# A tower of field pairs: multiplies ahead of tails, top layers dealt anew, and a new start of the first chunk

## What was changed

Six things change. In every chunk `take_tails` follows the multiply of its step where it stood before it (the turns of chunk 0 for blocks 1 and 2 excepted). The portions of the top layers per fourth step are dealt anew, the last layer's two matmuls go behind the last step, `z` keeps four tiles twice instead of three, and `y` lies in `h2`. Of the splits of `W` one is done before the first step and one behind each of the first 25 multiplies. The turns and spreads of blocks 1 and 2 move into steps 1 and 2 of chunk 0, with the halves of `t_ps` as banks for blocks 0 and 1, and the order of look-ups and id spreads before the first step is another. Two fields at a time are compared in `build_first`. The identity for the turns has a semaphore of its own, apart from `picks`, and the replication matrix shrinks from 1,024 columns to `REP` = 544. Products of chunk 0 are summed in bursts of two.

```diff
@@ -52,7 +52,7 @@
 RAW_RING = 8
-RAW_LEAD = 3
+RAW_LEAD = 4
 ZK = 8
@@ -63,10 +63,12 @@
 BURST = 4
+FIRST_BURST = 2
 E_RING = 4
...
 S_RING = 4
+REP = PER * P + EMB
 S_SLOT = [0, 1, 2, 3, 0, 1, 2, 0, 1, 3]
@@ -98,9 +100,9 @@
-SPLIT_START = 6
+SPLIT_START = 1
 SPLIT_AFTER = [0] * NG
-for g in (1, 3, 5, 6, 7, 8, 9, 9, 10, 11, 12, 13, 15, 16, 18, 19, 21, 23, 25, 28):
+for g in range(PIECES - SPLIT_START):
     SPLIT_AFTER[g] += 1
@@ -108,9 +110,12 @@
 TURN_STEP = {4: 2, 5: 6, 6: 12, 7: 20, 8: 28, 9: 36}
-FIRST_TURN_STEP = {3: 3, 4: 7, 5: 12, 6: 18, 7: 25, 8: 33, 9: 37}
-SPREAD_AFTER = {at + part + 1: (n, part) for n, at in {2: -1, **FIRST_TURN_STEP}.items() for part in range(2)}
+FIRST_TURN_STEP = {1: 1, 2: 2, 3: 3, 4: 7, 5: 12, 6: 18, 7: 25, 8: 33, 9: 37}
+SPREAD_AFTER = {at + part + 1: (n, part) for n, at in FIRST_TURN_STEP.items() if n > HOT for part in range(2)}
 NEXT_TURN_STEP = {0: 38, 1: 48, 2: 50, 3: 54}
+
+
+SPREAD_BESIDE = {FIRST_TURN_STEP[n]: n for n in range(1, HOT + 1)}
@@ -127,7 +132,7 @@
-Z_TWICE = 3
+Z_TWICE = 4
@@ -152,7 +157,8 @@
-MLP_PART = dealt(MLP_UNITS, zip(range(3, NG, 4), (4, 3, 4, 3, 4, 3, 4, 3, 2, 2, 2, 2, 2)))
+
+MLP_PART = dealt(MLP_UNITS, [*zip(range(3, 52, 4), (4, 3, 2, 4, 1, 3, 4, 3, 2, 2, 1, 3, 4)), (NG - 1, H2T)])
 LAST_PART = dealt(MLP_UNITS, zip(range(3, 28, 4), MLP_DEPTH))
...
@@ -215,8 +221,8 @@
-        rep = S[:, S_RING - 1, :, :].rearrange("p a b -> p (a b)").rearrange("p (a h m) -> p a h m", a=PER, h=2)
-        rep_raw = prod[:, PROD_RING - 1, :, :].rearrange("p a b -> p (a b)")
+        rep = S[:, S_RING - 1, :, :].rearrange("p a b -> p (a b)")[:, 0:REP]
+        rep_raw = prod[:, PROD_RING - 1, :, :].rearrange("p a b -> p (a b)")[:, 0:REP]
...
@@ -332,9 +339,9 @@
             sp.sem_inc(y_free, 1)
-            sp.dma_start(picks[:, :], t_pick).then_inc(consts_in, FULL)
+            sp.dma_start(picks[:, :], t_pick).then_inc(picks_in, FULL)
+            sp.dma_start(ident[:, :], t_ident).then_inc(ident_in, FULL)
             sp.dma_start(rep_raw, t_rep).then_inc(rep_in, FULL)
-            sp.dma_start(ident[:, :], t_ident).then_inc(consts_in, FULL)
             sp.wait_ge(qp_made, 2)
@@ -431,6 +438,11 @@
             def spread_ids(b, w, done):
+                if b > 0:
+                    if w == 0:
+                        pe.wait_ge(oh_built, b * PER)
+                    else:
+                        pe.wait_ge(ways_kept, b)
                 for r in range(b * PER * BT, (b + 1) * PER * BT):
@@ -438,15 +450,18 @@
             def spread_rows(n, part):
-                bank = z_ps if n < HOT else mlp_ps
+                bank = t_ps[:, 1, 2 * part:2 * part + 2, :].rearrange("p a b -> p (a b)") if n < HOT else mlp_ps
                 pe.wait_ge(tails, n + 1)
-                if n or part:
+                if n == 0:
+                    pe.wait_ge(rep_made, 1)
+                elif n < HOT:
+                    pe.wait_ge(s_made, 2 * (n - 1) + part + 1)
+                else:
                     pe.wait_ge(s_made, 2 * n + part)
-                else:
-                    pe.wait_ge(rep_made, 1)
                 for a in range(2):
                     for h in range(2):
-                        last = pe.matmul(bank[:, a * CHUNK:(a + 1) * CHUNK], rep[:, 2 * part + a, h, :], HL[:, n % HL_RING, h, :],
+                        at = (PER - 1 - 2 * part - a) * P + (1 - h) * EMB
+                        last = pe.matmul(bank[:, a * CHUNK:(a + 1) * CHUNK], rep[:, at:at + P], HL[:, n % HL_RING, h, :],
                                          start=(h == 0), stop=(h == 1))
@@ -486,6 +501,8 @@
                     pe.wait_ge(z_kept, done * (ZT - 1))
+                    if done > 1:
+                        pe.wait_ge(mlp_kept, (done - 1) * MLP_ITEMS)
                 if n == 0 and k == ZT - 1:
@@ -522,9 +539,15 @@
                         turn(c + ahead, n)
+                    if first and step in SPREAD_BESIDE and SPREAD_BESIDE[step] < HOT:
+                        for part in range(2):
+                            spread_rows(SPREAD_BESIDE[step], part)
                     if step in LOOK_UP_STEP and not last:
...
                     transform(c, step, par, first)
+                    if first and step in SPREAD_BESIDE and SPREAD_BESIDE[step] >= HOT:
+                        for part in range(2):
+                            spread_rows(SPREAD_BESIDE[step], part)
                     if first and step in SPREAD_AFTER:
@@ -536,11 +559,10 @@
                             sum_pairs(c - 1, g, False)
-                    if step % BURST == 1 and step > BURST:
-                        for g in range(step - BURST - 1, step - 1):
+                    burst = FIRST_BURST if first else BURST
+                    if step % burst == 1 and step > burst:
+                        for g in range(step - burst - 1, step - 1):
                             sum_pairs(c, g, first)
-                if not first and not last:
-                    pe.wait_ge(mlp_kept, c * MLP_ITEMS)
@@ -562,25 +584,25 @@
             pe.wait_ge(qp_made, 2)
-            for b in range(HOT):
-                if b > 0:
-                    pe.wait_ge(oh_built, b * PER)
-                spread_ids(b, 0, q_spread)
-                if b > 0:
-                    pe.wait_ge(ways_kept, b)
-                spread_ids(b, 1, way_spread)
-                if b > 0:
-                    pe.wait_ge(consts_in, 2 * FULL)
-                    turn(0, b - 1, first=True)
-                pe.wait_ge(hot_split, b + 1)
-                for f in range(b * PER, (b + 1) * PER):
-                    look_up(0, f, first=True)
+            for w, done in enumerate((q_spread, way_spread)):
+                spread_ids(0, w, done)
+            pe.wait_ge(hot_split, 1)
+            for f in range(2):
+                look_up(0, f, first=True)
+            spread_ids(1, 1, way_spread)
+            for f in range(2, PER):
+                look_up(0, f, first=True)
+            spread_ids(1, 0, q_spread)
+            pe.wait_ge(picks_in, FULL)
+            turn(0, 0, first=True)
+            pe.wait_ge(hot_split, 2)
+            for f in range(PER, PER + 2):
+                look_up(0, f, first=True)
             for part in range(2):
                 spread_rows(0, part)
-            turn(0, 1)
-            for part in range(2):
-                spread_rows(1, part)
-            turn(0, HOT)
+            for f in range(PER + 2, 2 * PER):
+                look_up(0, f, first=True)
+            pe.wait_ge(ident_in, FULL)
             chunk(0, 0, first=True)
@@ -627,12 +649,13 @@
             def keep_spread(n, part):
-                bank, slot = z_ps if n < HOT else mlp_ps, FIRST_S_SLOT[n]
+                bank = t_ps[:, 1, 2 * part:2 * part + 2, :].rearrange("p a b -> p (a b)") if n < HOT else mlp_ps[:, :]
+                slot = FIRST_S_SLOT[n]
                 users = [m for m in range(n) if FIRST_S_SLOT[m] == slot]
...
                 act.wait_ge(s_spread, 2 * n + part + 1)
-                nc.scalar.activation(S[:, slot, 2 * part:2 * part + 2, :].rearrange("p a b -> p (a b)"), bank[:, :], ACT.Copy
+                nc.scalar.activation(S[:, slot, 2 * part:2 * part + 2, :].rearrange("p a b -> p (a b)"), bank, ACT.Copy
                                      ).then_inc(s_made, 1)
...
@@ -682,6 +706,9 @@
                         keep_turned(c + ahead, n, (par + ahead) % 2)
+                    if first and step in SPREAD_BESIDE:
+                        for part in range(2):
+                            keep_spread(SPREAD_BESIDE[step], part)
                     if first and step in SPREAD_AFTER:
@@ -697,24 +724,21 @@
             load_hot(1)
-            for n in range(RAW_LEAD):
-                load_piece(n)
+            load_piece(0)
             hot_head(0)
+            load_piece(1)
             keep_ways(0)
+            load_piece(2)
             hot_head(1)
+            load_piece(3)
             split_heads(0)
...
             act.wait_ge(rep_in, FULL)
-            nc.scalar.activation(S[:, S_RING - 1, :, :].rearrange("p a b -> p (a b)"), rep_raw, ACT.Copy).then_inc(rep_made, 1)
-            for n in range(HOT):
-                split_heads(2 * n + 1)
-                keep_turned(0, n, 0)
-                split_heads(2 * n + 2)
-                for part in range(2):
-                    keep_spread(n, part)
-            keep_turned(0, HOT, 0)
-            split_heads(SPLIT_START - 1)
+            nc.scalar.activation(rep, rep_raw, ACT.Copy).then_inc(rep_made, 1)
+            keep_turned(0, 0, 0)
+            for part in range(2):
+                keep_spread(0, part)
             chunk(0, 0, first=True)
@@ -734,11 +758,12 @@
-            def build_first(f):
-                dve.wait_ge(q_spread, f // PER + 1)
+            def build_first(k):
+                dve.wait_ge(q_spread, 2 * k // PER + 1)
                 for t in range(QT):
```

(53 more changed lines are left out.)

## The program it belongs to

```python
e = jnp.stack([tbl_0[ids[:, 0]], ..., tbl_39[ids[:, 39]]], axis=1)      # (2048, 40, 32)
# _L0_rec_ref:
xi = inputs[:, iidx, :]                                                  # 780 pairs, i < j
xj = inputs[:, jidx, :]
out = jnp.einsum('bpd,pde,bpe->bp', xi, bilinear_matrices, xj)
...
h = jnp.concatenate([z, dense_ctx], axis=1)                              # 796
h = jnp.maximum(h @ W_top1 + b_top1, 0.0)                                # 512
h = jnp.maximum(h @ W_top2 + b_top2, 0.0)                                # 256
y = h @ W_top3
```

## Baseline

| what | value |
| --- | --- |
| time, median of three | 741.62 us |
| the profiled execution's own time, and its span | 738.76 us, 737.0 us |
| TensorE busy | 673.5 us, 91% of the span |
| VectorE busy | 591.3 us, 80% |
| ScalarE busy | 221.8 us, 30% |
| GpSimd busy (512 gathers of 958 ns) | 490.5 us, 67% |
| VectorE: one multiply of four pairs, one split of `W`, one tail | 1171 ns, 1153 ns, 428 ns |
| chain that ended last | PE 65%, DVE 18%, issue 9%, ACT 4%, DMA 3% |
| TensorE busy between 200 and 300 us, granted clock | 95.92 us of 100, 1.00 |
| TensorE busy between 20 and 40 us, 60 and 80 us | 11.88 us at clock 0.63, 16.88 us at 0.76 |
| VectorE busy between 40 and 60 us, 200 and 300 us | 18.79 us of 20, 83.75 us of 100 |
| GpSimd, gathers begun between 300 and 400 us | 77, busy 72.74 us |

### One profiled run, no edit

How to read it: one execution, slowest core, us unless ns; L and a number is a source line. 1 busy time by engine, 2 the same in 40 slices (tenths; PEclk the granted TensorE clock), 3 DMA queues, 4 the chain that set the end, 5 groups by cost and what they waited for, 6 DMA issues and landing times.

```text
span 737.0 us, 15551 instructions
## 1 busy us (share of the span) xinstructions
PE 673.5 (91%) x6272; PEld 496.0 (67%) x6272; DVE 591.3 (80%) x608; ACT 221.8 (30%) x484; POOL 490.5 (67%) x516
## 2 busy tenths in 40 slices
PE   5577789899998999899998999899998999899998
PEld 5444556567766777567766777567776777587775
DVE  6698978778887788787887788887887788867884
ACT  5564623114321414214331324214331224111101
POOL 5777777777767777677767777677767777674000
PEclk9696989999999999999999999999999999999999
DMA  7352252462436343453426334463335434352210
GB/s 200 106 125 65 67 157 67 137 174 72 130 98 178 99 115 101 143 154 94 119 81 185 107 101 129 124 167 101 95 103 170 124 100 127 113 136 71 69 44 1
DMA packets 78055, 83.79 MB, mean 114 GB/s; under 512 B 16648, under 2 KB 62480, under 8 KB 77984
## 3 DMA queue, kind: packets, MB, share of 16 engines
q1 hardware_dynamic: 59200, 66.87, 28.8%
q0 software_dynamic: 16384, 8.42, 8.0%
q10 hardware_dynamic: 2400, 7.51, 3.7%
HBM read 64.31 MB, written 18.42 MB: 112 GB/s over the span
## 4 chain that ended last, share of the span: by engine, by line
PE 65%; DVE 18%; issue 9%; ACT 4%; DMA 3%; SPq 1%; DVEq 0%; ACTq 0%
PE z_ps L480 25%; PE t_ps L466 21%; DVE prod L765 14%; PE mlp_ps L500 9%; PE hot_ps L429 3%; DVE W L729 2%; PE turn_ps L415 2%; DVE picked L751 2%; DMA ident<-in_ident 1%; ACT HL L627 1%; ACT X L621 1%; DMA s_rows<-HL 1%; PE turn_ps L412 1%; PE mlp_ps L515 1%; PE hot_ps L515 1%
## 5 line engine op out<-in xcount | busy, mean ns | idle before, releaser
L389 POOL DMA_INDIRECT E<-in_tbl,idx x512 | 490.3, 958 | 183.9 <-issue 152.7
L765 DVE TENSOR_TENSOR prod<-t_ps,X 128x1024 f32<-128x1024 f32 (+1 forms) x440 | 501.9, 1171 | 65.4 <-PE t_ps L466 48.6
L466 PE MATMUL t_ps<-S,W 128*128 128x256 f32 x1680 | 285.9, 302 | 44.1 <-DVE prod L765 40.5
L466 PEld LDWEIGHTS t_ps<-S,W 128*128 128x128 f32 x1680 | 226.4, 192 | 106.7 <-DVE prod L765 76.4
L480 PE MATMUL z_ps<-prod,picks 128*32 128x256 f32 x3360 | 219.9, 392 | 0.0
L480 PEld LDWEIGHTS z_ps<-prod,picks 128*32 128x32 f32 x3360 | 105.5, 112 | 75.1 <-issue 6.9
L500 PE MATMUL mlp_ps<-z,stage 128*128 128x256 f32 x392 | 93.1, 379 | 0.0
L621 ACT ACTIVATE X<-turn_ps 128x256 f32<-128x256 f32 x80 | 30.6, 383 | 177.9 <-PE turn_ps L415 169.6
L734 DVE TENSOR_TENSOR HL<-X,HL 128x256 fp32r<-128x256 f32 x80 | 34.3, 428 | 60.1 <-ACT HL L627 59.6
L500 PEld LDWEIGHTS mlp_ps<-z,stage 128*128 128x128 f32 x392 | 70.6, 190 | 7.6
L651 ACT ACTIVATE z<-z_ps 128x256 f32<-128x256 f32 x48 | 18.3, 381 | 114.0 <-PE z_ps L480 113.7
(11 more groups left out here) (48 smaller groups left out, 205.0 us busy)
## 6 DMA issues: line engine op xcount, KB each, us to landing
S<-s_rows SPq DMA_DIRECT2D x280, 128.0 KB
s_rows<-HL SPq DMA_DIRECT2D x70, 256.0 KB
E<-in_tbl,idx POOLq DMA_INDIRECT x512
qp<-qp_rows SPq DMA_DIRECT2D x28, 256.0 KB
stage<-in_m ACTq DMA_DIRECT2D x26, 240.0 KB, 4.0
stage<-in_w SPq DMA_DIRECT2D x1, 1792.0 KB, 7.8
z<-in_hot ACTq DMA_DIRECT2D x2, 512.0 KB, 5.3
dense<-in_dense SPq DMA_DIRECT2D x8, 128.0 KB
```

Of the source, the lines that this page charges most:

```text
L389: pool.indirect_dma_start(out=E[:, e % E_RING, bt, s * EMB:(s + 1) * EMB], out_offset=None, in_=tables[f], in_offset=bass.IndirectOffsetOn ...
L466: last = pe.matmul(t_ps[:, (g + par) % 2, a, :], W[:, end - P:end], S[:, slot, a, :], start=True, stop=True)
L765: nc.vector.tensor_tensor(prod[:, g % PROD_RING, 0:size, :], t_ps[:, (g + par) % 2, 0:size, :], X[:, x_slot(m, par), :].unsqueeze(1).broad ...
```

## On the chip

Run time stayed within half a per cent, up by 0.37%.

The changed kernel takes 742.86 us (median of 20 runs, 737.85 to 747.7) against 740.49 us of the kernel before (20 runs, 734.29 to 744.18): ratio 1.0037, 95% interval 1.002 to 1.0053. It is slower by 0.4%, a small difference but clear of noise. The profiled execution took 744.44 us with a span of 742.6 us; for the kernel before these are 738.76 and 737.0 us. Times in this document are medians over all runs of a kernel; the ratios leave out slow executions, over 1.5% above the fastest of the same kernel, which are one of ten of the kernel with the tails of blocks 3 and 4 ahead and three of ten of the kernel before with its tails behind (its other seven have a median of 738.35 us).

What follows compares the result with a forecast made beforehand. VectorE was taken to pace chunk 0 and TensorE the rest, except around the turns. From 741.6 us, 7 us (chunk 0) and 11 us (steady chunks) were taken off: 723.6, say 724 us, 8 in 10 between 712 and 737.

Steps and rivals of the forecast that it cites:

- The start: Before chunk 0's steps: first transform moves from 31.14 us to near 20 us, most of these 11 us not reaching the end.
- Chunk 0: First chunk, paced by VectorE: 7 us gained, with moved splits giving 5.8 us and bursts removing perhaps a third of 10.3 us.
- The steady chunks: Chunks after chunk 0: multiply ahead of copies and tail at turns saves 45% of TensorE's 24.4 us multiply waits, 11 us.
- 1 us of delay leaves the path: At each of 70 turns, multiply goes first and about 1 us of delay goes, paying only where TensorE waits.
- fill some of the rest: Steady chunks: dealt portions of the top layers fill some turns without a gain from the multiply's order; no size given.
- The other side: Multiply plus split, 2.3 us, in 25 early steps at low clock; chunk 0 12 us later, steady waits move: 754 us.

## Looking back

### Why the prediction was wrong

The prediction was 724 us with a range of 712 to 737 us; the time is 742.86 us. The main cause: taking VectorE's tails (operations of 0.42 us that complete the rows from which `S` is filled) behind the multiplies costs the changed kernel 13 us, because `S` then comes late, and the prediction had counted the new order as a gain. First its steps, in the order in which it argued, then the cause.

**The start.** It took the first transform from 31.14 us to about 20 us, 11 us, and said that most of this would not reach the end. The 31.14 us were misread: that transform is the first in the chain of waits, and TensorE began its first one at 26.09 us. After the change it came at 22.32 us, 3.77 us earlier, and the first multiply at 23.23 us instead of 29.78 us. After three steps the changed kernel was 1.27 us behind (38.47 against 37.20 us). Before the change the turns and spreads of blocks 1 and 2 ran ahead of the steps, while VectorE split `W`; now they stand inside steps 1 and 2, where the steps wait for them. The prediction named this and gave it no price.

**Chunk 0.** It counted 7 us gained, and 4.19 us were lost by the first multiply of chunk 1 (140.36 to 144.55 us). The step that failed is the price of the tails' new place in this chunk, which was not in the sum. There `S` is filled by a chain turn, copy, tail, spread, copy, and TensorE, whose next transforms stand behind the spread, waited 12.0 us for tails against 6.5 us before. With the tails of chunk 0 alone put back first, chunk 1's first multiply came at 137.01 us, 3.35 us earlier than before the change, and the kernel took 738.56 us, 4.3 us less than the changed one. So about half of the 7 us was there, and the tails' order ate it and more. The size is rough: in the seven kernels that had the new start and chunk 0's tails ahead, one profiled execution each, that multiply came between 135.42 and 139.16 us, 1.2 to 4.9 us earlier than before. And the price belongs to the new start: on the kernel before, the tails behind the multiplies left it at 140.35 us in the one execution profiled.

**The steady chunks.** It took 45% of a 24.4 us wait, 11 us, as a gain. The wait fell by 17.5 us, to 6.9 us. The step that failed is "1 us of delay leaves the path": the multiply needs no tail, but the transform some steps later does, through `S`, and that path had no slack. Block 1's tail came 2.50 us after the start of its turn instead of 1.39 us (chunk 3, step 48), and TensorE's wait for the loads of `S` rose from 0.5 to 14.5 us. 14.0 of 17.5 us were handed back in this way, and by single runs of each kernel the stretch from chunk 1's to chunk 7's first multiply was even longer: 505.07 against 502.75 us.

**The main cause, measured.** With all tails ahead again and everything else of the change kept, the kernel took 729.71 us, ratio 0.9868 (0.9822 to 0.9913), with no wait for `S` and 13.1 us of waits for multiplies. The tails' order thus costs 13 us in this kernel, and the other parts gain about 10 us. Of these 10 us the dealt portions of the top layers, with the last layer's new place, are worth 7.7 us: with the old portions in the kernel with all tails first it took 737.42 us. The prediction gave them no number of their own ("fill some of the rest"). They removed 8.3 us of the wait for multiplies, and 2.9 us of waits for `S` went too, so little was left that the tails' order could win. On the kernel before, that order alone changed nothing measurable: ratio 0.9975 (0.9933 to 1.0016), 7.1 us less wait for multiplies and 10.3 us more for `S`.

**The other side.** The strongest way to a loss was put at 754 us, by VectorE's 2.3 us per step in chunk 0, a low clock there, and a steady wait that moves to the next step. Multiplies 3 to 10 took 17.76 us, 2.54 us each, and TensorE's granted clock did fall, to 0.50 to 0.56 from 99.08 to 105.25 us behind a wait for a tail, but the loss in chunk 0 was 4.19 us, not 12 us. The steady wait did move, but to another resource, the loads of `S`.

**How a tail makes `S` late.** `S` is filled by SyncE's queue, and this queue is one chain over four blocks: a store, the wait for its landing, four load issues of 1.73 us together, then the next block. The chain of the changed kernel that ended last shows it in one piece, from block 1's tail at step 48 of chunk 3 to block 4's rows, for which step 10 of chunk 4 waited until 412.54 us (start us, us, what; `HL` is the tail, `s_rows<-HL` a block's store until it landed, `S<-s_rows` the last of block 4's loads):

```profile
385.59 0.43 DVE HL L758
386.03 2.03 DMA s_rows<-HL
...
389.85 3.51 DMA s_rows<-HL
...
395.15 2.91 DMA s_rows<-HL
...
401.54 6.04 DMA s_rows<-HL
...
408.93 3.47 DMA S<-s_rows
```

From the store of block 1 to that of block 4 it took 14.9 to 16.8 us at this place in the ten kernels measured, with the tails ahead of the multiplies or behind them, so a delay at the head is not made up on the way: with block 1's tail behind its multiply, block 4's loads were issued 23.3 to 23.9 us after the start of block 1's turn, with it ahead 21.9 to 22.4 us (five kernels each, means over chunks 2 to 6). With the turns of blocks 2, 3 and 4 a step earlier the wait for `S` stayed at 16.0 us; with block 1's tail ahead of its multiply besides, it fell to 8.1 us and the time from 736.01 to 728.74 us. With the tails of blocks 3 and 4 ahead, adding block 1's took the time from 737.53 to 729.07 us. By these medians (of 8 and 10 runs against 4 each) one tail of 0.42 us per chunk, moved by 1.1 us, is worth 7 to 8 us of the kernel. The size is less sure than the sign: in the second pair the wait for `S` fell by only 3.4 us and the wait for multiplies not at all, and in the profiled executions the stretch from chunk 1's to chunk 7's first multiply shortened by 10.2 and 3.4 us. Part may be the clock that each stall costs (last section); the rest is open.

Another link of the chain is the longest, and it was not tried. Block 4's store stands behind two loads of spread ids in the queue, and its loads were issued 4.3 to 6.3 us after it in chunks 1 to 6 of all ten kernels measured (6.06 us here, 401.54 to 407.60 us); in chunk 7, which has no such loads, it took 2.5 to 3.1 us. That the two loads are the reason is not shown; to issue them behind block 4's store would test it.

What stays open is also the worth of the single parts of the new start (the splits' schedule, bursts of two, the merged compares): together they bring 3.08 us by chunk 1's first multiply (137.28 against 140.36 us in the kernel with all tails first, within the 1.2 to 4.9 us above), and they were not run apart.

### What to carry to other kernels

Before an operation is moved behind another because the next one doesn't need it, follow its result to the consumer that does, through stores, loads and the queue that issues them, and ask how long that chain already is against the steps it has. A queue that waits for each landing before the next issue passes a delay at its head to everything behind it, so look at its first link first: here moving later ones earlier left the wait for `S` as it was (16.2 to 16.0 us) or traded it for a wait for multiplies (8.4 us with 12.4 instead of 6.6 us), until the first was moved too. When a change of several parts nets out at nothing, undo the part that reorders before giving up the rest: here a 0.4% loss was a gain of 10 us and a loss of 13.

### What the runs showed of the hardware

The wait for `S` can cost more than its length. In the changed kernel TensorE stood for 3.29 us at step 10 of chunk 4, and the matmuls behind it ran slowly, as its timeline shows, beside eight matmuls of the same kind 9 us earlier:

```profile
403.27 1.20 PE L481 MATMUL t_ps<-S,W 128*128 128x256 f32 x8
...
412.54 2.05 PE L481 MATMUL t_ps<-S,W 128*128 128x256 f32 x8 [3.29 <-DMA S<-s_rows]
```

The stretches around it (window us, length, busy time and instructions of PE, PEld, DVE, ACT and POOL, granted clock, DMA share, GB/s):

```profile
404.00:408.00 4.00, 3.46 (x30) 2.72 (x33) 3.82 (x4) 0.68 (x2) 3.09 (x4) 1.00 0.37 116
409.00:412.50 3.50, 0.25 (x6) 0.00 (x0) 0.06 (x1) 0.38 (x1) 2.59 (x4) 0.94 0.88 238
412.50:414.50 2.00, 1.96 (x9) 1.99 (x10) 0.73 (x1) 0.00 (x0) 1.70 (x2) 0.50 0.31 51
414.50:417.00 2.50, 2.50 (x15) 2.15 (x14) 1.92 (x3) 0.77 (x3) 1.89 (x3) 0.79 0.78 213
417.00:420.00 3.00, 3.00 (x39) 1.93 (x38) 2.81 (x4) 2.85 (x6) 2.08 (x4) 1.00 0.32 103
```

The granted clock was 0.50, the lower of the two levels (1.2 GHz), right behind the wait, and was back at 1.00 from 417 us. Until then TensorE lost about 2.00 x 0.50 + 2.50 x 0.21 = 1.5 us at full speed, on top of the 3.29 us. In the kernel before, with waits of at most 1.4 us between 110 and 700 us, every stretch of 100 us from 200 to 600 us had a granted clock of 1.00; in the changed kernel the stretch from 400 to 500 us had 0.97. A shorter wait was followed by it too, the 2.04 us one in chunk 0 (0.50 and 0.56 in the 6.17 us behind it). The Trainium skill, "TensorE: Matmul & The Clock Gate", section "HAM oscillation — how this bites in real kernels", describes DMA waits after which the next tile starts at the lower clock; this trace agrees, with the numbers above.
